# A depthwise convolution as TensorE products: pairs of channels on the two row halves of the array

## The chip, the cores and the metric

The kernel runs on all 8 cores of one Trainium2 chip, one image of the batch on each core. The time is the device time of the slowest core in microseconds. Before the change the median of three runs is 1357.92 us (1356.86 to 1361.80). Numbers from inside the kernel come from one profiled execution, read on its slowest core.

## The reference

The input is x of 8 x 64 x 256 x 256 in float32. For each image:

```python
x = conv1x1(x, w_in) + b_in                    # 64 -> 256 channels
xp = x cut into patches of 8 x 8
xp = irfft2(rfft2(xp) * fft_filter)            # a circular filter per channel, patch by patch
x = depthwise_conv7x7(x, w_dw) + b_dw          # 'SAME', per channel
x = gelu(x, approximate=False)
y = conv1x1(x, w_out) + b_out                  # 256 -> 64 channels
```

Both middle steps are linear in each channel by itself. For each channel they can be merged into one matrix (called composite here) that takes an 8 x 8 patch to the 14 x 14 pixels that it reaches.

## The kernel before, in words

There are three stages, one after the other on each core.

The first stage (`conv_in_beside_composites`) computes the first convolution and, beside it, the composites of all 256 channels. The hidden activations and the composites go to DRAM, in groups of four channels.

The second stage (in `composites_applied_then_conv_out`) is the one that the change touches. A hidden channel lies as 128 partitions (a block of 16 x 8 pixels: two patches, one above the other, the upper patch on partitions 0 to 63 and the lower on 64 to 127) by 16 x 32 blocks. Each of its 256 channels is done so:

- SP loads the group's hidden values (`load_h`, L514) and its raw composites (`load_e`, L509) into rings of three slots. It goes through the groups in order: for group k it issues the load of h for k + 2, the load of the composites for k + 3, and then stores group k's Gelu outputs (`store_g`: four small copies at L522, each behind its channel's Gelu, then five stores at L527).
- ScalarE splits the composites: it casts them to a rounded high part `ehi` (`composite_hi`, L653), four casts a group, two groups ahead of its own Gelus, one cast ahead of each Gelu. The Gelu of a channel (L673) waits for TensorE (`mm_done`), reads PSUM and writes `g`.
- VectorE splits the hidden values into `hi` (L748) and `lo` (L756), in a ring of four channels (`V_SLOTS`), and computes the low part of the composites `elo` (L722) in between, one part per channel, for the next group.
- TensorE (`product`, L599) multiplies. Each product is high x high, low x high or high x low, for each of two horizontal block shifts (dx), so `terms` has six entries; each channel's output lies in two PSUM banks (b = 0, 1), and there are four such channel buffers (`BUFS`).

A channel has products of two kinds. The "over" products take all 128 partitions of the input block to the 128 outputs of the block that is offset by half a patch row; there are 12 for each channel (6 terms x 2 banks). The rest of a patch's reach falls outside that block and is taken by products on 64 partitions: `under` (partitions 64 to 127 of the even channel, 48 outputs) and `above` (partitions 0 to 63 of the odd channel, 128 outputs). Those are issued alternately for a pair of channels, 12 of each, after the over products of both. For each pair of channels these are 24 products on 128 partitions and 24 on 64.

TensorE waits, before the over products of channel c, for `h_lo` at c + 1 (its values are split), for `e_lo` (the group's composites are split) and for `g_done` at c - 3 (the PSUM buffer is free). The last two products of a pair raise `mm_done` by one each. The order on each engine is that of its program; nothing is planned at run time.

The third stage loads the Gelu outputs back and computes the last convolution (L634), with a first part kept in SBUF (`direct`).

Of the kernel before, what the change touches and what calls it, by code (L numbers as in the profile page):

```python
# [33 lines left out]
BLK_Y, BLK_X = 2 * PATCH, PATCH  # L34
PX = BLK_Y * BLK_X
ROWS_R = PATCH + SPREAD
GRP = 4
# [5 lines left out]
def real(ap):  # L43

    return ap.bitcast(F32R)

def wait(eng, sem, count):

    if count > 0:  # L50
        eng.wait_ge(sem, count)
# [347 lines left out]
def composites_applied_then_conv_out(nc, sems, b_in_r, b_dw_r, e_dram, h_dram, h_last, w_out_t, b_out_c, g_dram, y):  # L399
# [6 lines left out]

    GROUPS, _, STORED, _, BX = h_dram.shape
    BY = STORED + 1
    C, D = w_out_t.shape  # L410
# [9 lines left out]
    BUFS = 4  # L420
    BESIDE = ROWS_R - BLK_Y
# [3 lines left out]
    OVER_AT, BESIDE_AT = (0, BESIDE), (BLK_Y, BESIDE - BLK_Y)  # L425
# [3 lines left out]
    V_SLOTS = 4  # L429
# [23 lines left out]
    with ExitStack() as ctx:  # L453
# [7 lines left out]
        n = Stage(nc, sems, mem, "sp")  # L461
# [16 lines left out]
        zero = n.sem("zero")  # L478
        h_hi, h_lo = n.sem("h_hi"), n.sem("h_lo")
        e_hi, e_lo = n.sem("e_hi"), n.sem("e_lo")  # L480
        mm_done, g_done = n.sem("mm_done"), n.sem("g_done")
        g_stored = [n.sem(f"g_stored{i}") for i in range(2)]
        direct_put = [n.sem(f"direct_put{i}") for i in range(2)]
# [13 lines left out]
        def window(q):  # L497

            c0 = 1 if q % BLK_X < HALO else 0
            if q < DIRECT:  # L500
                return direct[:, :, q, :, c0:c0 + BX]
            i, l = divmod(q - DIRECT, LOAD)
            return graw[:, i % SLOTS, :, l, :, c0:c0 + BX]
# [81 lines left out]
        @block.tensor  # L585
        def _(pe):

            def product(c, b, parts, at, rows, down, dx, e, v, start, stop):

                k, j = divmod(c, GRP)  # L590
                split = SPLIT_T[c % 2]
                t0, t1 = ((0, split), (split, TY))[b]
                first = AT[c % 2] if b == 0 else BANK
                bank = ps[:, c % BUFS, first:first + (t1 - t0) * TROW].rearrange("p (t c) -> p t c", c=TROW)
                r0, r1 = max(t0 - down, 0), min(t1 - down, BY)
                c0, cols = ((PAD, BX), (0, TROW))[dx]
                at += j * E_ROWS
                weights = e[parts, k % E_SLOTS, dx].rearrange("p j r x -> p (j r x)")
                return pe.matmul(bank[0:rows * BLK_X, r0 + down - t0:r1 + down - t0, 0:cols],  # L599
                                 real(weights[:, at * BLK_X:(at + rows) * BLK_X]),  # L600
                                 real(v[parts, c % V_SLOTS, r0:r1, c0:c0 + cols]), start=start, stop=stop,
                                 skip_group_check=True)

            terms = [(dx, e, v) for dx in (1, 0) for e, v in ((ehi, hi), (ehi, lo), (elo, hi))]
            pe.wait_ge(zero, 14)
            for c in range(C):
                k, j = divmod(c, GRP)
                pe.wait_ge(h_lo, c + 1)
                pe.wait_ge(e_lo, 4 * (k + 1))
                wait(pe, g_done, c - BUFS + 1)  # L610
                for b in range(2):
                    for m, (dx, e, v) in enumerate(terms):
                        product(c, b, slice(0, 128), OVER_AT[c % 2], BLK_Y, c % 2, dx, e, v, m == 0, False)
                if c % 2 == 0:
                    continue
                for b in range(2):
                    for m, (dx, e, v) in enumerate(terms):
                        last = m == len(terms) - 1
                        under = product(c - 1, 1 - b, slice(64, 128), BESIDE_AT[0], BESIDE, 1, dx, e, v, False, last)
                        above = product(c, b, slice(0, 64), BESIDE_AT[1], BLK_Y, 0, dx, e, v, False, last)  # L620
                under.then_inc(mm_done, 1)
                above.then_inc(mm_done, 1)

            pe.wait_ge(w_split, 2)

            pe.wait_ge(g_done, C)
            for q in range(STEPS):

                pe.wait_ge(g_lo, q + 1)
                wait(pe, y_out[q % 2], (q - NB) // 2 + 1)  # L630
                big, rest = ghi[:, q % HI_SLOTS], window(q)
                terms = [(f, a, v) for f in range(KH) for a, v in ((0, big), (1, big), (0, rest))]
                for i, (f, a, v) in enumerate(terms):
                    mm = pe.matmul(y_ps[0:D, q % NB].rearrange("p (t c) -> p t c", c=BX),  # L634
                                   real(w_parts[:, f, a]), real(v[:, f]), start=i == 0, stop=i == len(terms) - 1)
                mm.then_inc(y_done, 1)
# [10 lines left out]
        @block.scalar  # L647
        def _(act):
            def composite_hi(k, d, half):
                act.wait_ge(e_loaded[k % E_SLOTS], DMA * (k // E_SLOTS + 1))  # L650
                wait(act, mm_done, (k - E_SLOTS + 1) * GRP)
                comp = eraw[64:128, k % E_SLOTS, :, :, REACH[d]].rearrange("p r c x -> p c r x")
                act.copy(real(ehi[64 * half:64 * half + 64, k % E_SLOTS, d, :,  # L653
                                  PATCH * half:PATCH * half + SPREAD, 0:comp.shape[3]]), comp).then_inc(e_hi, 1)

            AHEAD = E_SLOTS - 1

            act.wait_ge(zero, 14)
            for k in range(AHEAD):
                for part in range(4):  # L660
                    composite_hi(k, part % 2, 1 - part // 2)
            act.wait_ge(b_loaded, 2 * DMA)
            for c in range(C):
                k, j = divmod(c, GRP)
                if k + AHEAD < GROUPS:
                    composite_hi(k + AHEAD, j % 2, 1 - j // 2)
                if j == 0:

                    wait(act, g_stored[k % 2], G_DMAS * DMA * (k // 2))
                    wait(act, direct_put[k % 2], GRP * DMA * (k // 2))  # L670

                act.wait_ge(mm_done, c + 1)
                act.activation(g[:, k % 2, j],  # L673
                               ps[:, c % BUFS, AT[c % 2]:AT[c % 2] + TY * TROW].rearrange("p (t c) -> p t c", c=TROW)[:, :, 0:TX],
                               ACT.Gelu, bias=b_dw[:, c:c + 1]).then_inc(g_done, 1)

            act.wait_ge(w_loaded, 2 * DMA)
            for q in range(STEPS + LAG):
                if q < STEPS:

                    if q < DIRECT:
                        for sem in direct_put:
                            act.wait_ge(sem, GRP * DMA * GROUPS // 2)
                    elif q >= STEPS - LOAD:
                        act.wait_ge(last_loaded[q % LOAD], DMA * KH)
                    else:
                        i = (q - DIRECT) // LOAD
                        act.wait_ge(gelu_loaded[i % SLOTS], DMA * KH * (i // SLOTS + 1))
                    wait(act, y_done, q - HI_SLOTS + 1)
                    act.copy(real(ghi[:, q % HI_SLOTS]), window(q)).then_inc(g_hi, 1)  # L690
                if q >= LAG and (q - LAG) % 2 == 0:
                    src, dst = put_y(act, q - LAG)
                    act.activation(dst, src, ACT.Identity, bias=bias[:, 0:1]).then_inc(y_out[0], 1)  # L693
# [22 lines left out]
        def _(dve):  # L716
# [21 lines left out]
            for c in range(C):  # L738
                k, j = divmod(c, GRP)
                if j == 0:  # L740
                    dve.wait_ge(h_loaded[k % H_SLOTS], DMA * (k // H_SLOTS + 1))
                    dve.wait_ge(h_put, k + 1)
                src = h[:, k % H_SLOTS, :, j, :]
                big, rest = (t[:, c % V_SLOTS, :, PAD:PAD + BX] for t in (hi, lo))
                in_bias = b_in[:, c:c + 1]

                wait(dve, mm_done, c - V_SLOTS + 1)
                dve.tensor_scalar(real(big), src, in_bias, None, ALU.add).then_inc(h_hi, 1)  # L748
                if c == 0:
                    for part in range(4):  # L750
                        composite_lo(0, part % 2, 1 - part // 2)
                if k + 1 < GROUPS:
                    composite_lo(k + 1, j % 2, 1 - j // 2)

                dve.wait_ge(h_hi, c + 1)
                dve.scalar_tensor_tensor(real(rest), src, in_bias, big, ALU.add, ALU.subtract).then_inc(h_lo, 1)  # L756
# [84 lines left out]
```

## Time and profile before

| what | value |
|---|---|
| median of 3 runs | 1357.92 us |
| the profiled execution's own time | 1365.34 us |
| its span, slowest core (core 7) | 1363.5 us |
| spans of the 8 cores | 1347.3 to 1363.5 us |
| TensorE busy / weight loads / VectorE / ScalarE | 88% / 77% / 68% / 54% |
| products (of these in the second stage) | 10000 (6144) |
| second stage, first to last product | 409.5 to 1090.7 us |

The profile gives, for each engine, when an instruction began and how long it took, and for an idle time what ended it. A share of busy time is an average: products are pipelined, the next begins while the last is still under way, so a busy TensorE can have free steps between the starts of its products. The starts show these. PEclk is the granted clock as a share of full speed.

### The profile page before, as it was taken

The numbers are of one execution on the slowest core, as the hardware profiler recorded it, in microseconds if no ns is written. First come the engines' busy times: TensorE is split into PE (matmuls) and PEld (weight loads), VectorE is DVE, ScalarE is ACT, GpSimd is POOL, SyncE is SP. The second block draws the span as 40 slices with busy tenths as digits, with TensorE's granted clock in tenths as the row PEclk, the third lists the DMA queues.
The fourth block names the chain that finished last, engine by engine and source line by source line (L and its number), as shares of the span: only waits on it lengthen the run. The fifth ranks groups of instructions, "written<-read, shape, count | busy, mean of one in ns | idle before, by whom it ended". The sixth has DMA issues, their size and how long they took to land.

```text
span 1363.5 us, 25423 instructions; the slowest of 8 cores (1347.3 to 1363.5 us)
## 1 busy us (share of the span) xinstructions
PE 1202.9 (88%) x10000; PEld 1050.3 (77%) x10000; DVE 930.4 (68%) x1283; ACT 738.8 (54%) x1006; POOL 23.6 (2%) x73
## 2 busy tenths in 40 slices
PE   2988998899949999999999999999999968877776
PEld 2988988899949999998989999998988933333332
DVE  4757676667656666666666666766666569988887
ACT  2645564556534445444454444544444478877776
POOL 0000000000010000000000000000000000000000
PEclk8988998899979999999999999999999989989999
DMA  8499999899895878877878777887887679999994
GB/s 180 110 268 286 244 279 271 234 269 268 239 258 142 226 207 228 225 206 209 216 202 223 219 207 212 226 226 203 210 211 200 176 261 328 325 324 316 323 330 95
DMA packets 249308, 319.85 MB, mean 235 GB/s; under 512 B 15116, under 2 KB 195942, under 8 KB 242150
## 3 DMA queue, kind: packets, MB, share of 16 engines
q1 hardware_dynamic: 249190, 318.22, 84.2%
q8 instruction: 80, 1.31, 0.4%
q14 instruction: 38, 0.31, 0.1%
HBM read 156.42 MB, written 153.09 MB: 227 GB/s over the span
## 4 chain that ended last, share of the span: by engine, by line
PE 32%; DMA 19%; DVE 9%; issue 4%; ACT 4%; SPq 3%; ACTq 0%; DVEq 0%
PE out_ps L599 28%; DMA sp_eraw<-composites 14%; PE out_ps L634 4%; DMA y<-h_last 3%; DVE h_last L769 3%; DVE out_graw L766 3%; SPq L527 3%; ACT out_ghi L690 2%; ACT sp_ehi L653 1%; DVE sp_elo L722 1%; DVE sp_lo L756 1%; ACT sp_g L673 1%; DVE out_direct L766 1%; DMA sp_b_dw<-b_dw_r 1%; SPq L522 0%
## 5 line engine op out<-in xcount | busy, mean ns | idle before, releaser
L599 PE MATMUL out_ps<-sp_hi,sp_ehi 128*128 128x272 f32 (+9 forms) x2048 | 513.2, 311 | 36.9 <-DVE sp_lo L756 36.8
L599 PE MATMUL out_ps<-sp_lo,sp_ehi 128*128 128x272 f32 (+9 forms) x2048 | 495.6, 296 | 0.0
L599 PE MATMUL out_ps<-sp_hi,sp_elo 128*128 128x272 f32 (+9 forms) x2048 | 494.3, 296 | 0.0
L599 PEld LDWEIGHTS out_ps<-sp_hi,sp_ehi 128*128 128x128 f32 (+2 forms) x2048 | 326.3, 174 | 76.3 <-issue 41.0
L599 PEld LDWEIGHTS out_ps<-sp_hi,sp_elo 128*128 128x128 f32 (+2 forms) x2048 | 337.2, 175 | 0.0
L599 PEld LDWEIGHTS out_ps<-sp_lo,sp_ehi 128*128 128x128 f32 (+2 forms) x2048 | 335.8, 175 | 0.0
L653 ACT CAST sp_ehi<-sp_eraw 64x448 fp32r<-64x448 f32 (+1 forms) x256 | 135.5, 531 | 331.6 <-DMA sp_eraw<-composites 326.9
L634 PE MATMUL out_ps<-out_ghi,out_w_parts 128*64 128x512 f32 x512 | 169.3, 412 | 60.5 <-DVE out_graw L766 48.4
L748 DVE TENSOR_SCALAR sp_hi<-sp_h,sp_b_in 128x512 fp32r<-128x512 f32 x256 | 124.1, 485 | 131.0 <-DMA sp_h<-hidden 109.4
L673 ACT ACTIVATE sp_g<-out_ps,sp_b_dw 128x561 f32<-128x561 f32 x256 | 186.6, 730 | 47.8 <-PE out_ps L599 41.8
L722 DVE TENSOR_TENSOR sp_elo<-sp_eraw,sp_ehi 64x448 fp32r<-64x448 f32 (+1 forms) x256 | 144.1, 564 | 97.0 <-ACT sp_ehi L653 92.7
L756 DVE SCALAR_TENSOR_TENSOR sp_lo<-sp_h,sp_b_in,sp_hi 128x512 fp32r<-128x512 f32 x256 | 193.0, 754 | 8.3
L238 PE MATMUL in_psx<-in_w_hi,in_xsplit 128*128 128x256 f32 x512 | 143.7, 309 | 38.5 <-DVE in_h_first L313 16.7
L634 PEld LDWEIGHTS out_ps<-out_ghi,out_w_parts 128*64 128x64 f32 x512 | 62.9, 138 | 139.6 <-DVE out_graw L766 91.6
L766 DVE TENSOR_TENSOR out_graw<-out_graw,out_ghi 128x1024 fp32r<-128x1024 f32 x112 | 136.0, 1226 | 27.1 <-ACT out_ghi L690 26.2
L238 PEld LDWEIGHTS in_psx<-in_w_hi,in_xsplit 128*128 128x128 f32 x512 | 102.2, 200 | 43.1 <-issue 23.8
L239 PE MATMUL in_psx<-in_w_lo,in_xsplit 128*128 128x256 f32 x512 | 134.5, 291 | 0.0
L690 ACT CAST out_ghi<-out_graw 128x1024 fp32r<-128x1024 f32 x112 | 113.1, 1058 | 0.7
L693 ACT ACTIVATE h_last<-out_ps,out_bias 64x512 f32<-64x512 f32 x64 | 82.7, 1292 | 54.5 <-PE out_ps L634 38.4
L239 PEld LDWEIGHTS in_psx<-in_w_lo,in_xsplit 128*128 128x128 f32 x512 | 102.5, 200 | 0.0
L265 PE MATMUL in_tp<-in_wdw_mov,in_tap_tab 128*128 128x192 f32 (+2 forms) x784 | 101.8, 284 | 0.0
L265 PEld LDWEIGHTS in_tp<-in_wdw_mov,in_tap_tab 128*128 128x128 f32 x784 | 98.7, 203 | 0.2
(55 smaller groups left out, 1099.6 us busy)
## 6 DMA issues: line engine op xcount, KB each, us to landing
sp_h<-hidden SPq DMA_DIRECT2D x64, 960.0 KB, 9.6
out_graw<-gelu SPq DMA_DIRECT2D x54, 1056.0 KB, 13.7
hidden<-in_h_first SPq DMA_DIRECT2D x64, 512.0 KB, 5.1
hidden<-h_last SPq DMA_DIRECT2D x56, 512.0 KB, 6.9
gelu<-sp_g SPq DMA_DIRECT2D x64, 363.0 KB
gelu<-sp_g SPq DMA_DIRECT2D x64, 330.0 KB
in_xs<-x SPq DMA_DIRECT2D x32, 512.0 KB, 8.2
y<-h_last SPq DMA_DIRECT2D x16, 1024.0 KB, 14.7
```

The source lines that it names most:

```text
L238: pe.matmul(out, lhs, real(whi[:, :]), start=True, stop=False)
L239: mm = pe.matmul(out, lhs, real(wlo[:, :]), start=False, stop=True)
L265: mm = pe.matmul(tp[a % 2][:, at // BANK, at % BANK:at % BANK + wide], real(tap_tab[:, (X * 2 * ROWS + t) * 2 * PATCH:][:, 0:128]), real(w ...
L599: return pe.matmul(bank[0:rows * BLK_X, r0 + down - t0:r1 + down - t0, 0:cols], real(weights[:, at * BLK_X:(at + rows) * BLK_X]), real(v[p ...
L634: mm = pe.matmul(y_ps[0:D, q % NB].rearrange("p (t c) -> p t c", c=BX), real(w_parts[:, f, a]), real(v[:, f]), start=i == 0, stop=i == len ...
L653: act.copy(real(ehi[64 * half:64 * half + 64, k % E_SLOTS, d, :, PATCH * half:PATCH * half + SPREAD, 0:comp.shape[3]]), comp).then_inc(e_h ...
L673: act.activation(g[:, k % 2, j], ps[:, c % BUFS, AT[c % 2]:AT[c % 2] + TY * TROW].rearrange("p (t c) -> p t c", c=TROW)[:, :, 0:TX], ACT.G ...
L690: act.copy(real(ghi[:, q % HI_SLOTS]), window(q)).then_inc(g_hi, 1)
L722: dve.tensor_tensor(real(elo[64 * half:64 * half + 64, k % E_SLOTS, d, :, PATCH * half:PATCH * half + SPREAD, 0:cols]), comp, ehi[64:128, ...
L748: dve.tensor_scalar(real(big), src, in_bias, None, ALU.add).then_inc(h_hi, 1)
L756: dve.scalar_tensor_tensor(real(rest), src, in_bias, big, ALU.add, ALU.subtract).then_inc(h_lo, 1)
L766: dve.tensor_tensor(real(window(q)), window(q), ghi[:, q % HI_SLOTS], ALU.subtract).then_inc(g_lo, 1)
```

## The change

A pair of channels is now one step of TensorE's loop, and all its products are on 64 partitions. What was one product over 128 partitions is two, one for each half of the partitions, and both add into the same PSUM bank. So that the halves never add into one bank at the same time, the lower half first works on the even channel and the upper half on the odd one; then they swap, behind a new semaphore `half_done`, which counts the finished first passes of each bank. The `under` and `above` products follow as before. For each pair there are 72 products on 64 partitions. The waits of both channels are now made at the pair's start (`h_lo` at c + 2, `g_done` at c - 2), and the counts of `mm_done` that ScalarE and VectorE wait for are rounded to pairs.

```diff
+        half_done = n.sem("half_done")
...
+            LOWER, UPPER = slice(0, 64), slice(64, 128)
             pe.wait_ge(zero, 14)
-            for c in range(C):
-                k, j = divmod(c, GRP)
-                pe.wait_ge(h_lo, c + 1)
-                pe.wait_ge(e_lo, 4 * (k + 1))
-                wait(pe, g_done, c - BUFS + 1)
+            for c in range(0, C, 2):
+
+                pe.wait_ge(h_lo, c + 2)
+                pe.wait_ge(e_lo, 4 * (c // GRP + 1))
+                wait(pe, g_done, c + 2 - BUFS)
                 for b in range(2):
                     for m, (dx, e, v) in enumerate(terms):
-                        product(c, b, slice(0, 128), OVER_AT[c % 2], BLK_Y, c % 2, dx, e, v, m == 0, False)
-                if c % 2 == 0:
-                    continue
+                        low = product(c, b, LOWER, OVER_AT[0], BLK_Y, 0, dx, e, v, m == 0, False)
+                        high = product(c + 1, b, UPPER, OVER_AT[1], BLK_Y, 1, dx, e, v, m == 0, False)
+                    low.then_inc(half_done, 1)
+                    high.then_inc(half_done, 1)
+                for b in range(2):
+
+                    pe.wait_ge(half_done, 2 * c + 2 * (b + 1))
+                    for dx, e, v in terms:
+                        product(c + 1, b, LOWER, OVER_AT[1], BLK_Y, 1, dx, e, v, False, False)
+                        product(c, b, UPPER, OVER_AT[0], BLK_Y, 0, dx, e, v, False, False)
                 for b in range(2):
                     for m, (dx, e, v) in enumerate(terms):
                         last = m == len(terms) - 1
-                        under = product(c - 1, 1 - b, slice(64, 128), BESIDE_AT[0], BESIDE, 1, dx, e, v, False, last)
-                        above = product(c, b, slice(0, 64), BESIDE_AT[1], BLK_Y, 0, dx, e, v, False, last)
+                        under = product(c, 1 - b, UPPER, BESIDE_AT[0], BESIDE, 1, dx, e, v, False, last)
+                        above = product(c + 1, b, LOWER, BESIDE_AT[1], BLK_Y, 0, dx, e, v, False, last)
                 under.then_inc(mm_done, 1)
                 above.then_inc(mm_done, 1)
...
-                act.wait_ge(mm_done, c + 1)
+
+                act.wait_ge(mm_done, c + 2 - c % 2)
...
-                wait(dve, mm_done, c - V_SLOTS + 1)
+
+                wait(dve, mm_done, (c - V_SLOTS) // 2 * 2 + 2)
```

## Rows read from the trace of the kernel before

**Rows 1.** busy by stretch: engines, granted clock, DMA share, GB/s; the second stage

```profile
409.00:1095.00 686.00, 665.25 (x6144) 625.86 (x6144) 442.53 (x764) 319.52 (x505) 18.11 (x61) 0.99 0.77 208
```

**Rows 2.** waits, 430 to 1060 us: us in total, times, longest

```profile
ACT sp_ehi L653 <- DMA sp_eraw<-composites: 304.3, 59, 8.2
...
ACT sp_g L673 <- PE out_ps L599: 18.3, 20, 2.5
...
PE out_ps L599 <- DVE sp_lo L756: 16.2, 16, 2.1
```

**Rows 3.** timeline of TensorE, a pair without stalls: start us, us, instruction

```profile
718.43 0.40 PE L599 MATMUL out_ps<-sp_hi,sp_ehi 128*128 128x272 f32 x1
...
718.66 0.30 PE L599 MATMUL out_ps<-sp_lo,sp_ehi 128*128 128x272 f32 x1
...
721.55 0.29 PE L599 MATMUL out_ps<-sp_hi,sp_elo 128*128 128x256 f32 x1
...
721.77 0.42 PE L599 MATMUL out_ps<-sp_hi,sp_ehi 64*48 64x306 f32 x2
...
721.96 0.38 PE L599 MATMUL out_ps<-sp_lo,sp_ehi 64*48 64x306 f32 x2
...
723.25 0.36 PE L599 MATMUL out_ps<-sp_hi,sp_elo 64*48 64x224 f32 x2
...
723.55 0.40 PE L599 MATMUL out_ps<-sp_hi,sp_ehi 128*128 128x272 f32 x1
```

**Rows 4.** timeline of ScalarE: one loop, and the first and last leading cast

```profile
437.98 0.58 ACT L653 CAST sp_ehi<-sp_eraw 64x448 fp32r<-64x448 f32 x1 [4.10 <-DMA sp_eraw<-composites]
...
618.39 0.58 ACT L653 CAST sp_ehi<-sp_eraw 64x448 fp32r<-64x448 f32 x1 [6.43 <-DMA sp_eraw<-composites]
...
621.62 0.73 ACT L673 ACTIVATE sp_g<-out_ps,sp_b_dw 128x561 f32<-128x561 f32 x1
...
622.88 0.73 ACT L673 ACTIVATE sp_g<-out_ps,sp_b_dw 128x561 f32<-128x561 f32 x1
...
627.36 0.58 ACT L653 CAST sp_ehi<-sp_eraw 64x448 fp32r<-64x448 f32 x1 [3.75 <-DMA sp_eraw<-composites]
...
640.19 0.58 ACT L653 CAST sp_ehi<-sp_eraw 64x448 fp32r<-64x448 f32 x1 [7.34 <-DMA sp_eraw<-composites]
...
1067.34 0.58 ACT L653 CAST sp_ehi<-sp_eraw 64x448 fp32r<-64x448 f32 x1 [5.08 <-DMA sp_eraw<-composites]
```

**Rows 5.** timeline of the SP queue: the load of the composites

```profile
630.18 0.83 SPq L509 DMA_DIRECT2D sp_eraw<-composites  x1
```

**Rows 6.** weight loads of L599 by shape: count, busy us, mean ns, idle before

```profile
L599 PEld LDWEIGHTS out_ps<-sp_hi,sp_ehi 64*128 64x128 f32 x512 | 95.6, 187 | 0.0
...
L599 PEld LDWEIGHTS out_ps<-sp_hi,sp_ehi 64*48 64x48 f32 x512 | 61.4, 120 | 20.1 <-issue 20.1
```

**Rows 7.** timeline, TensorE and VectorE behind the cast at 618.39

```profile
620.47 0.40 PE L599 MATMUL out_ps<-sp_hi,sp_ehi 128*128 128x272 f32 x1 [0.46 <-DVE sp_lo L756]
...
621.38 0.75 DVE L756 SCALAR_TENSOR_TENSOR sp_lo<-sp_h,sp_b_in,sp_hi 128x512 fp32r<-128x512 f32 x1
```

**Rows 8.** timeline of TensorE behind longer idle times

```profile
706.82 0.40 PE L599 MATMUL out_ps<-sp_hi,sp_ehi 128*128 128x272 f32 x1 [1.81 <-DVE sp_lo L756]
...
713.32 0.40 PE L599 MATMUL out_ps<-sp_hi,sp_ehi 128*128 128x272 f32 x1
...
760.74 0.40 PE L599 MATMUL out_ps<-sp_hi,sp_ehi 128*128 128x272 f32 x1 [1.33 <-DVE sp_lo L756]
...
1048.64 0.40 PE L599 MATMUL out_ps<-sp_hi,sp_ehi 128*128 128x272 f32 x1 [2.05 <-DVE sp_lo L756]
```

**Rows 9.** busy by stretch, behind the start at 706.82 (clock after POOL)

```profile
707.80:711.20 3.40, 3.40 (x18) 3.40 (x17) 2.97 (x6) 2.09 (x4) 0.00 (x0) 0.50 0.32 83
```

**Rows 10.** timeline of TensorE, the end of the second stage

```profile
1055.13 0.40 PE L599 MATMUL out_ps<-sp_hi,sp_ehi 128*128 128x272 f32 x1
...
1090.63 0.36 PE L599 MATMUL out_ps<-sp_hi,sp_elo 64*48 64x224 f32 x2
```

## The prediction

> **What bounds the kernel now.** I read the three stages first, then the waits of the second one, then TensorE's instructions one by one, and last the loads that its helpers wait for.
>
> The second stage (from 409 to 1095 us) is the only one the change touches. TensorE is busy in 665 of its 686 us, at a granted clock of 0.99, with the DMA engines at 0.77 [rows 1]. That looks like a stage bound by TensorE, and it is the reading to distrust. In the waits of the middle of the stage, ScalarE waits 304.3 us for the raw composites (59 waits, about 5 us in each group of four channels), while it waits for TensorE for only 18.3 us, and TensorE waits for VectorE for 16.2 us [rows 2]. So two things of nearly one length run side by side: TensorE's own work, and a loop through ScalarE, the SP queue and a load.
>
> TensorE's work: a pair of channels takes 5.12 us (718.43 to 723.55) [rows 3]. It is 24 products on all 128 partitions, then 24 on 64, issued as 12 side-by-side pairs. After its first step the full part has 22 steps in 2.89 us (718.66 to 721.55), 131 ns each. The half part has 10 steps between 721.96 and 723.25, 129 ns for each pair. The remainder is at the two seams: 0.22 us from the last full product to the first half one and 0.19 to the next; then 0.30 to the next full one and 0.23 after that [rows 3].
>
> The loop: ScalarE does the first cast of a group at 618.39, and its fourth Gelu ends at 623.61 (622.88 + 0.73), so 5.22 us [rows 4]. SP then issues the last stores, the load of the hidden rows and, at 630.18, the load of the composites, 6.57 us after that Gelu [rows 5]. That load lets the cast at 640.19 begin, 10.01 us later [rows 4]. That is 21.80 us for two groups (the composites are loaded two groups ahead, so even and odd groups form two loops), 10.9 per group. Over the stage, 59 spacings of such casts take 629.4 us (437.98 to 1067.34), 10.67 us each [rows 4]; TensorE alone would need 2 x 5.12 = 10.23. TensorE is in the loop only where ScalarE waits for it: 18.3 us of 629 [rows 2]. Two interleaved loops mean that a delay in one group counts half in the mean spacing. So a TensorE that is never late gains 18.3 / 2 = 9.2 us here, and no more, however fast it is.
>
> **The change part by part.**
>
> *Pair products on 64 partitions instead of full ones (removes the seams).* 24 full products become 48 on 64 partitions, in 24 side-by-side pairs of the same columns (272 or 256). I take a pair at what a full product costs, 131 ns, since the pairs seen now cost the same per column as full products do. No seam is left, as everything is on 64 partitions: 24 x 0.131 + 12 x 0.129 = 4.69 us against 5.12, so 0.43 less for each pair of channels and 55 us in all if TensorE set the time. It doesn't: this is worth at most the 9.2 us above, plus the tail. From 1055.13 to the last product at 1090.63 [rows 10] no composites are waited for, seven pairs at 5.1: 7 x 0.42 = -2.9 us.
>
> What a pair of 128-column loads costs is not in the trace. A 128-column load on 64 partitions lasts 187 ns and one of 48 columns 120 [rows 6]: 0.84 ns a column, so 107 and 40 ns of loading. One after the other they would be 147, more than the 129 of a step: they overlap. So from below a slot is 131 ns. If both shared one path at the least rate that those steps allow (176 columns in 129 ns), 256 columns would take 188 ns: the upper end, +1.37 us on each pair of channels. I take 131.
>
> *The waits on half_done.* Each stands at least 6 slots (0.8 us) behind the products that it waits for, and a product lasts 0.30 us [rows 3]: nothing. From above it holds up what is left of the last product, under 0.3 us a pair; were that so, everything queued behind it on TensorE would stand, and 0.13 of the 0.43 would remain.
>
> *Both channels are awaited before the pair starts (h_lo at c + 2).* This is the part that costs. Behind a late load TensorE, which waits for the first channel only, starts at 620.47, 2.08 us after the cast at 618.39 [rows 4, 7]. The second channel is ready at 622.13 (621.38 + 0.75), 3.74 us after the cast [rows 7]; TensorE doesn't wait for that now, it has 12 products to do first. After the change it begins the group at cast + 3.74, and works 2 x 4.69 + 0.2 until its last product is out: cast + 13.3. ScalarE's third Gelu of the next group stands 3.23 us behind that group's cast (621.62 against 618.39) [rows 4], so it waits whenever the spacing is under 10.1 us. Of the 59 spacings 25 are (they alternate: 8.97 from 618.39 to 627.36, then 12.83 to 640.19 [rows 4]); they are short by 24.4 us in sum. Today's wait is 18.3 [rows 2]. The difference counts half: +3.0 us. Bounds: from below -9.2 (ScalarE never waits); from above the whole 1.66 us of the later start in each of the 25, 25 x 1.66 / 2 = +20.8.
>
> Queued behind the waiting product is all of TensorE; the Gelus wait for that, and behind the Gelus SP's stores and the next two loads. The g_done wait (now c - 2 at the pair's start) is on Gelus over by cast + 2.6, before cast + 3.74: nothing. VectorE's and ScalarE's new mm_done counts name the same end of a pair as before: nothing.
>
> *The clock.* TensorE will stand still longer in each group: 10.67 - 9.38 against 10.67 - 10.23. Now it starts again at 706.82 after 1.81 us of idleness, and the following 3.4 us run at a granted clock of 0.50 (the 1.2 GHz level): that pair ends at 713.32, 6.50 us instead of 5.12, so 1.38 lost [rows 8, 9]. There are four such stretches between 430 and 1060 us, each behind an idle time of 1.7 to 2.1 us (the last behind 2.05, at 1048.64); the one of 1.33 us, at 760.74, has none [rows 8]. After the change the idle time is the spacing less 9.6; 21 of 59 spacings exceed 11.3. That is 17 more falls, 23.5 us of TensorE's time, half of it 11.7 in the loop if every one reaches a Gelu. Part of it meets slack, so I take +8; from below 0 (no fall, or all in slack), from above 23.5.
>
> **Sum:** +3.0 + 8 - 2.9 = +8.1 us. On the profiled execution's 1365.34 that gives 1373.4; the runs' median, 1357.92, stands 7.4 under that execution and carries the forecast: 1366 us.
>
> **Rivals.**
>
> A, the loop sets the time and the clock falls: the sum, 1366, with 1359 to 1378 as its own range. For it: ScalarE's 304 us of waiting for the load. Against: the share of falls that meets slack isn't measured.
>
> B, the same without more falls: +3.0 - 2.9, 1358. For it: no stretch of the trace shows TensorE in this shorter rhythm. Against: the four falls.
>
> C, a faster TensorE evens the loop, ScalarE no longer waits: -9.2 - 2.9, 1346. For it: TensorE is busy in 665 of 686 us [rows 1], and in pairs like that of rows 3 it waits for nothing. Were the loop short throughout, the whole -55 would come, 1303; against that stand the 59 waits.
>
> D, the other size: two full-width loads hinder each other. From a slot of about 155 ns TensorE has 2 x 5.27 = 10.5 a group and decides. At 160 ns it is 10.8, plus some 0.4 where the late start meets short spacings: 64 x 0.53, 1392. At 188 ns it is 12.1: 64 x 1.45 = +93, 1451. Were the halves not side by side at all, which is the change not doing what it says, 24 x 0.131 more on each of 128 pairs: +400. Against all three: the overlap in rows 3 and 6.
>
> The skill (TensorEngine Tiling, Key Properties) has the row tiles load and multiply in parallel; by that D falls away, and the trace agrees for 48 beside 128 columns only.
>
> **How the numbers follow.** A 0.38, B 0.25, C 0.19 (0.03 of it for the full gain), D 0.18. Range 1346 to 1392: it holds A, B, the edge of C and the mild half of D. A difference of 0.5% (6.8 us) is about what these runs can tell from none. Slower by over that: D and over half of A, 0.42. Faster: C and little else, 0.20. Within: B and the rest of A, 0.38.
>
> **What would show it.** A pair of channels without a stall in 4.69 us from first product to first product, equal steps of 131 ns, no step of 0.2 at a seam. TensorE's idle time behind VectorE's lo near 1.2 us a group instead of 0.3, and its start 3.74 us behind the cast. The cast spacing still at 10.7. More slices below full clock in the second stage. Wrong, if the spacing drops below 10.5 (the loop was not the bound), or if the slot is over 150 ns.

## The result and the profile after

The changed kernel takes 1380.31 us (median of 4 runs, 1374.19 to 1392.13) against 1359.86 us (4 runs, 1356.86 to 1368.33) before: ratio 1.0128, 95% interval 1.0079 to 1.0178. Repeated later on another occasion the ratio was 1.0127 (1.0083 to 1.0171). The forecast was 1366 us, slower by 8: the direction and the range (1346 to 1392) hold, the size does not: it is 17 us by the ratio and 20 us by the medians, twice to two and a half times the forecast. The ratios here and below are taken over the fast runs alone, and so differ from the quotient of the medians (here 1.0150).

The second stage by stretches, with the columns of [rows 1]; the span of this profiled execution is 1379.6 us on its slowest core (core 5):

```profile
409.00:1110.00 701.00, 632.88 (x9190) 623.28 (x9186) 437.83 (x755) 317.42 (x503) 17.60 (x61) 0.97 0.77 202
```

TensorE has 9190 products here instead of 6144, yet it is busy for less time, 632.9 us instead of 665.3, in a stage that is longer. It does its work faster and stands still more. The granted clock fell from 0.99 to 0.97.

TensorE's timeline over one pair of channels without a stall (each row is two side-by-side products, "x2", started 1 to 11 ns apart); it answers to [rows 3]:

```profile
604.37 0.30 PE L600 MATMUL out_ps<-sp_hi,sp_ehi 64*128 64x272 f32 x2
604.51 0.30 PE L600 MATMUL out_ps<-sp_lo,sp_ehi 64*128 64x272 f32 x2
...
607.38 0.30 PE L600 MATMUL out_ps<-sp_hi,sp_elo 64*128 64x256 f32 x2
607.51 0.32 PE L600 MATMUL out_ps<-sp_hi,sp_ehi 64*48 64x306 f32 x2
607.66 0.31 PE L600 MATMUL out_ps<-sp_lo,sp_ehi 64*48 64x306 f32 x2
...
608.97 0.29 PE L600 MATMUL out_ps<-sp_hi,sp_elo 64*48 64x224 f32 x2
609.08 0.30 PE L600 MATMUL out_ps<-sp_hi,sp_ehi 64*128 64x272 f32 x2
```

24 slots in 3.14 us (604.37 to 607.51), 131 ns each, although each loads two sets of 128 columns. No step of 0.2 us is left where the shapes change: 0.13 into the last part, 0.11 out of it. The pair takes 4.71 us, against 5.12 before. TensorE's own gain is there in full.

The waits between 430 and 1060 us, with the columns of [rows 2] and on the same core as there (core 7):

```profile
ACT sp_ehi L662 <- DMA sp_eraw<-composites: 283.6, 57, 8.3
...
PE out_ps L600 <- DVE sp_lo L767: 62.9, 33, 4.5
...
ACT sp_g L683 <- PE out_ps L600: 49.8, 35, 3.2
```

ScalarE waits for the composites nearly as before (283.6 us, 304.3 in [rows 2]). TensorE's waits for VectorE's `lo` are 62.9 us instead of 16.2, and ScalarE's waits for TensorE, which the forecast had put at the root of the cost, rose from 18.3 to 49.8. Core 7 is the one with the most of these; in the mean of the eight cores they rose from 12.9 to 36.0 us, and TensorE's waits for `lo` from 15.9 to 58.0.

One late load on core 5, from the timelines of ScalarE, TensorE and VectorE and the stretch of lowered clock:

```profile
671.74 0.57 ACT L662 CAST sp_ehi<-sp_eraw 64x448 fp32r<-64x448 f32 x1 [7.01 <-DMA sp_eraw<-composites]
...
674.72 0.75 DVE L767 SCALAR_TENSOR_TENSOR sp_lo<-sp_h,sp_b_in,sp_hi 128x512 fp32r<-128x512 f32 x1
...
675.52 0.40 PE L600 MATMUL out_ps<-sp_hi,sp_ehi 64*128 64x272 f32 x2 [2.74 <-DVE sp_lo L767]
...
676.50:679.90 3.40, 3.40 (x36) 3.40 (x34) 2.76 (x5) 0.45 (x1) 0.29 (x1) 0.50 0.78 83
...
681.72 0.31 PE L600 MATMUL out_ps<-sp_hi,sp_ehi 64*128 64x272 f32 x2
...
686.65 0.73 ACT L683 ACTIVATE sp_g<-out_ps,sp_b_dw 128x561 f32<-128x561 f32 x1 [1.24 <-PE out_ps L600]
```

The cast is late (671.74), the second channel's `lo` ends at 675.47, and TensorE starts at 675.52, 3.78 us behind the cast: before, it was 2.08 [rows 4, 7]. It has been idle for 2.74 us. At 676.5 its granted clock falls to 0.50 (1.2 GHz) for 3.4 us, so the pair takes 6.20 us (675.52 to 681.72) instead of 4.71. The third Gelu of the next group then waits 1.24 us for TensorE: without the 1.49 us that the pair lost, it would not have waited. With it wait the stores and the load that stand behind it in the loop.

The same reading over all eight cores, from the instruction times in the traces. The legs are those of the forecast: first cast to the end of the fourth Gelu; from there to the issue of the load; from there to the cast that it releases. The legs are means over 58 groups; the time of a group is the spacing of TensorE's starts from group 2 to group 60. A fall is a stretch of lowered clock between 430 and 1065 us.

| mean of 8 cores | before | change | again |
|---|---|---|---|
| second stage, first to last product, us | 679.7 | 696.6 | 698.3 |
| group of four channels, us | 10.61 | 10.95 | 10.98 |
| ScalarE's leg, us | 5.44 | 5.82 | 5.84 |
| SP queue's leg, us | 5.21 | 5.35 | 5.42 |
| the load's leg, us | 10.64 | 10.69 | 10.67 |
| falls of the clock per core | 2.1 | 10.8 | 11.4 |

### The profile page after: what moved, and what is told of

Read it like the earlier page. It is cut to its first block, busy times and chain, and to the rows that moved or that the text cites. A ratio compares the mean times of both kernels' runs of the same rounds, so it can differ in the third digit from the quotient of the medians.

```text
span 1379.6 us, 31439 instructions; the slowest of 8 cores (1363.3 to 1379.6 us)
## 1 busy us (share of the span) xinstructions
PE 1167.4 (85%) x13072; PEld 1045.9 (76%) x13072; DVE 931.3 (68%) x1283; ACT 738.2 (54%) x1006; POOL 23.0 (2%) x73
## 4 chain that ended last, share of the span: by engine, by line
DMA 25%; PE 14%; DVE 10%; SPq 8%; ACT 7%; issue 7%; ACTq 0%; POOL 0%; DVEq 0%
DMA sp_eraw<-composites 22%; PE out_ps L600 10%; SPq L528 6%; PE out_ps L643 4%; DVE h_last L780 3%; DVE out_graw L777 3%; ACT sp_g L683 3%; ACT sp_ehi L662 2%; ACT out_ghi L700 2%; DVE sp_lo L767 1%; DMA y<-h_last 1%; DVE sp_elo L732 1%; SPq L515 1%; SPq L523 1%; DVE out_direct L777 1%
## 5 line engine op out<-in xcount | busy, mean ns | idle before, releaser
L600 PE MATMUL out_ps<-sp_hi,sp_ehi 64*128 64x272 f32 (+9 forms) x3072 | 474.8, 302 | 90.1 <-DVE sp_lo L767 89.9
L600 PE MATMUL out_ps<-sp_lo,sp_ehi 64*128 64x272 f32 (+9 forms) x3072 | 469.6, 299 | 0.0
L600 PE MATMUL out_ps<-sp_hi,sp_elo 64*128 64x272 f32 (+9 forms) x3072 | 468.3, 298 | 0.0
L600 PEld LDWEIGHTS out_ps<-sp_hi,sp_ehi 64*128 64x128 f32 (+1 forms) x3072 | 308.0, 183 | 99.6 <-DVE sp_lo L767 75.8
L600 PEld LDWEIGHTS out_ps<-sp_hi,sp_elo 64*128 64x128 f32 (+1 forms) x3072 | 308.8, 184 | 0.0
L600 PEld LDWEIGHTS out_ps<-sp_lo,sp_ehi 64*128 64x128 f32 (+1 forms) x3072 | 308.8, 184 | 0.0
```

## Experiments

### The later start alone

```diff
-                pe.wait_ge(h_lo, c + 1)
-                pe.wait_ge(e_lo, 4 * (k + 1))
-                wait(pe, g_done, c - BUFS + 1)
+                if c % 2 == 0:
+                    pe.wait_ge(h_lo, c + 2)
+                    pe.wait_ge(e_lo, 4 * (k + 1))
+                    wait(pe, g_done, c + 2 - BUFS)
```

> The kernel before, its products unchanged; only TensorE's waits are those of the change: both channels' split values (h_lo at c + 2) and the free buffers (g_done at c - 2) are awaited at the pair's start. Theory 1 (the later start feeds a loop of ScalarE, SP queue and load): TensorE starts a group 3.7 us behind the leading cast instead of 2.1 and still works 10.23 us on it, so ScalarE waits at spacings under 10.8 us; +12 to +22 us against before, ratio 1.009 to 1.016, as slow as the change itself. Theory 2 (what costs is in the 64-partition products or their semaphores): within 5 us of before.

Measured: 1393.30 us against 1371.36, ratio 1.0112 (1.0053 to 1.0171). Waits of its slowest core:

```profile
ACT sp_g L674 <- PE out_ps L599: 43.2, 33, 2.5
...
PE out_ps L599 <- DVE sp_lo L757: 34.6, 29, 2.2
```

The old products with the new waits are as slow as the change. The start is never under 3.78 us behind the cast on any core, ScalarE waits 43.2 us for TensorE (18.3 before; 48.5 against 12.9 in the mean of the cores), its leg is 6.02 us in the mean, and the group takes 10.97. So the waits at the pair's start suffice for the cost, and the 64-partition products aren't needed for it. The falls are 4.6 a core here, so fewer than half as many as in the change, with TensorE busier.

### The 64-partition products with the channels awaited one by one

The halves now work on the two banks of one channel, and swap there, behind `half_done` as in the change; the odd channel's first products stand 6 slots behind the even one's.

```diff
-                pe.wait_ge(h_lo, c + 2)
...
-                        low = product(c, b, LOWER, OVER_AT[0], BLK_Y, 0, dx, e, v, m == 0, False)
-                        high = product(c + 1, b, UPPER, OVER_AT[1], BLK_Y, 1, dx, e, v, m == 0, False)
+                for ch in (c, c + 1):
+                    pe.wait_ge(h_lo, ch + 1)
...
+                        low = product(ch, 0, LOWER, OVER_AT[ch % 2], BLK_Y, ch % 2, dx, e, v, m == 0, False)
+                        high = product(ch, 1, UPPER, OVER_AT[ch % 2], BLK_Y, ch % 2, dx, e, v, m == 0, False)
```

> All products on 64 partitions as in the change, but the halves work on the two banks of one channel (lower half on bank 0, upper on bank 1, later swapped), first for the even channel, then for the odd one, and each channel is awaited by itself; the odd one is needed 6 slots (0.8 us) after the even one. Theory 1: the start is 2.1 us behind the cast when nothing else is late, the second channel's wait makes it an effective 2.95; most of the change's cost goes: within 6 us of before, ratio 0.995 to 1.005, pair of channels at 4.7 us without stalls. Theory 2 (the 64-partition products cost): as the change, ratio 1.010 to 1.016.

Measured: ratio 1.0053 (1.0017 to 1.0089). That is just above the upper edge of what theory 1 gave (1.005), which its interval holds, and under all that theory 2 gave. A pair without stalls takes 4.70 us, the start is 2.06 us behind the cast at the least, ScalarE's leg 5.50 us in the mean, the SP leg 5.23 and the group 10.73. With the start back, over half of the cost is gone, with the same products and shapes. What is left came with 6.4 falls a core. But even a pair that is 8% shorter brings no gain: TensorE isn't what the group waits for.

### The composites' load out of the loop

The load moves one group ahead in the SP queue, in the change and in the kernel before:

```diff
-                if k + E_SLOTS < GROUPS:
-                    load_e(k + E_SLOTS)
+                if k + E_SLOTS + 1 < GROUPS:
+                    load_e(k + E_SLOTS + 1)
```

with one more `load_e(E_SLOTS)` ahead of the loop. In the change:

> The change, with the composites' load issued one group earlier in the SP queue (the ring has room: the slot is free by then). Theory 1: the load leaves the loop, ScalarE's 300 us of waiting for it go, groups come near TensorE's 9.4 us (9.5 to 9.9): 50 to 75 us under the change, ratio to before 0.95 to 0.975. Theory 3 (the rival: the DMA engines' throughput sets the group time, and an earlier load only queues earlier): no change, ratio 1.008 to 1.016.

Measured: ratio 0.9930 (0.9900 to 0.9960). This is a miss for both theories: the gain over the change is 2%, not the 4 to 6 expected, and more than none. Groups take 10.44 us in the mean. The waits of its slowest core between 430 and 1040 us show what came next:

```profile
ACT sp_g L684 <- PE out_ps L601: 308.2, 116, 8.0
DVE sp_hi L760 <- DMA sp_h<-hidden: 117.8, 42, 7.4
...
PE out_ps L601 <- DVE sp_lo L768: 43.3, 31, 4.1
```

ScalarE no longer waits for the composites at all, it waits for TensorE. But VectorE waits 117.8 us for the hidden values, up to 7.4 at a time, and TensorE still waits for VectorE: this points to a second strand of the loop, through the other load, nearly as long as the first. The experiment with both loads early tests it. In the kernel before:

> The kernel before with the same earlier load. Theory 1: groups at TensorE's own 10.23 us instead of 10.65, 25 us less, ratio 0.978 to 0.985; e3 is faster than e4 by 30 us or more, so the change is worth its seams once the loop is gone. Theory 3: no change, ratio 0.998 to 1.003.

Measured: ratio 0.9791 (0.9738 to 0.9844), as theory 1 had it. Groups take 10.31 us in the mean, near TensorE's 10.23, with 0.5 falls a core. What was expected of the change beside it was wrong: with this load early the change is slower than the kernel before (0.9930 against 0.9791), not 30 us faster, as its 9.4 us a group ran into the second strand. The kernel before, at 10.23 us a group, hardly meets that: TensorE waits for `lo` 2.9 us there in the mean of the cores, and 40.5 in the change.

### Both loads out of the loop

```diff
-                if k + H_SLOTS - 1 < GROUPS:
-                    load_h(k + H_SLOTS - 1)
+                if k + H_SLOTS < GROUPS:
+                    load_h(k + H_SLOTS)
```

with one more `load_h(H_SLOTS - 1)` ahead of the loop, on top of the earlier composites. In the change:

> The change, with both loads of a group (composites and hidden values) one group earlier in the SP queue. In the change with the composites alone earlier, VectorE still waited 118 us for the hidden values and groups took 10.4 us. Theory 1 (what is left is the same kind of loop, now through VectorE and the load of the hidden values): both gone, groups at TensorE's own 9.6 us (two pairs at 4.81), 50 to 70 us under before, ratio 0.950 to 0.963. Rival (the DMA engines' throughput keeps the groups at 10.4 us): ratio 0.990 to 0.996 as with the composites alone.

Measured: 1297.81 us against 1375.94, ratio 0.9467 (0.9412 to 0.9521), a little under the range. Its page's chain of waits, and the stretch of its second stage:

```profile
PE 50%; DVE 6%; DMA 6%; issue 4%; ACT 2%; SPq 0%; ACTq 0%; DVEq 0%
```

```profile
409.00:1020.00 611.00, 606.32 (x9150) 605.52 (x9152) 447.99 (x765) 317.45 (x503) 17.62 (x61) 0.99 0.85 232
```

TensorE is busy in 606 of 611 us and holds half of the chain (14% in the change, where the DMA held 25%). Groups take 9.55 us in the mean, and the DMA engines carry 232 GB/s instead of 202: so their throughput did not set the group time in the change. In the kernel before:

> The kernel before with both loads of a group one group earlier, the partner of the change with both loads early. Theory 1 (with the loads out of the loop TensorE's own work sets the second stage): groups at 10.23 us, as with the composites alone early, ratio 0.976 to 0.984, no clock falls but at the stage's ends; the distance to the change with both loads early is then the seams, 64 x (10.23 - 9.5) = 47 us. Rival (the earlier load of the hidden values gave the change its gain by itself): ratio 0.955 or below, groups under 10.2 us.

Measured: ratio 0.9793 (0.9742 to 0.9844), as theory 1 had it. Its stretch:

```profile
409.00:1060.00 651.00, 646.20 (x6051) 610.21 (x6052) 448.66 (x765) 319.44 (x508) 17.58 (x61) 0.99 0.86 219
```

On all eight cores a group takes 10.227 us, without scatter: twice the 5.11 of a pair. The second load brought nothing more here, since TensorE's own work was already the bound. So with both loads early the change is worth 655.9 - 612.5 = 43.4 us of the second stage (means of 8 cores, first to last product), where the seams of 64 groups at 2 x 0.41 would make 52. Groups at 9.55 us instead of 9.41 account for the difference. 0.08 of these 0.14 us are in nearly every group: one of its two pairs takes 4.79 us in the median on every core, with a first step of 0.22 us (617.23 to 617.45 on core 7). What that step waits for is not shown. On the whole kernel the medians are 1345.19 and 1297.81 us, taken on two occasions; by the ratios (0.9467 and 0.9793) the change gains 3.3% when both loads are early.

### The two together

The products of the second experiment with both loads early:

> All products on 64 partitions, each channel's halves on its own two banks (the second channel is awaited by itself, 0.8 us into the pair), and both loads one group earlier. Theory 1: pairs at 4.70 us, groups at 9.4 us, ratio 0.942 to 0.957, at or below the change with both loads early. Rival (throughput of the DMA engines): 0.99.

Measured: 1297.82 us, ratio 0.9444 (0.9384 to 0.9503). That is in the expected range. It can't be told from the change with both loads early by this measurement; groups take 9.49 us against 9.55.

### Filling the idle time

A `filler` is a product whose result the pair overwrites.

```diff
+                pe.wait_ge(h_lo, c + 1)
...
+                if c % GRP == 0:
+                    for _ in range(4):
+                        filler(c, LOWER)
+                        filler(c + 1, UPPER)
                 pe.wait_ge(h_lo, c + 2)
```

> The change, with four pairs of filler products (8 products of 256 columns on 64 partitions, 0.45 us a group, into the PSUM buffers that the pair is about to overwrite) ahead of each group's first pair, between the wait for the first channel and that for the second: they fall into TensorE's idle time when the load is late, and split it. Theory 1 (the clock's falls are the part of the cost that the forecast sized too small): falls between 430 and 1065 us go from about 11 a core to 6 or fewer, and the time is 4 to 12 us under the change's in the same call, although TensorE has 0.45 us more work a group. Rival (falls are only a sign of idle time and cost nothing in a loop that waits for loads): falls fewer or not, the time is that of the change or up to 10 us more.

Measured: ratio 1.0156 (1.0093 to 1.0220); the change itself on the same occasion, for which this was on record:

> The change itself, for comparison on the same chip in the same call: ratio to before 1.010 to 1.016, about 11 falls a core in the second stage.

gave 1.0127 (1.0083 to 1.0171). The falls went from 11.4 to 6.3 a core, nearly the 6 expected. The time did not drop by the 4 to 12 us: it is the change's within the intervals, which is what the rival gave. Groups take 10.92 us against 10.98, with half a microsecond more work in each. This does not decide it: fewer falls may have paid for the fillers' own time, or neither mattered.

## Why the prediction was right or wrong

**The pair without seams, 4.69 us**: measured 4.70 to 4.71, slots of 131 ns. Two loads of 128 columns side by side cost nothing more, so rival D (they hinder each other) is out. The waits on `half_done` cost nothing either, as the 24 slots in 3.14 us include them. Right.

**TensorE is not the bound**: right. The -55 us that the pair is worth by itself didn't come; the experiments with both loads early show 43.4 of them.

**The start at cast + 3.74**: 3.78 at the least on every core. The time was right; what it costs by itself is less clear than the forecast's +3.0. ScalarE's leg beyond its 5.22 us adds up to 34.9 us a core over the 58 groups, against 12.8 before. In the legs with no fall of the clock since the cast before them it is 13.2 us against 8.6, half of the difference +2.3. With the old, longer pair the same wait costs 1.1% by itself, as the first experiment shows, and with fewer falls.

**The falls**: five times as many was forecast (21 against 4 on the core of [rows 8]). There were 12 on that core, and 10.8 a core against 2.1. The cast spacings over 11.3 us came as forecast, 20.9 a core, but only 13.5 groups a core began behind an idle time of 1.7 us or more, and in 10.0 of these the clock fell. The idle time that the forecast took, the spacing less 9.6, was too long. The legs behind a fall hold 21.7 us a core beyond their 5.22, against 4.2 before, half of the difference +8.8, where the forecast took +8. That the size fits is in part luck: half as many falls came in addition as forecast, each with twice as much beside it. And a leg behind a fall is also one behind a late load, so not all of this is the clock's. A fall lengthens its pair by 1.48 us (1.38 before). If no leg is charged with more than that, 12.8 us are left of the 21.7, and 2.2 of the 4.2; by this estimate the falls themselves are at most +5.3, and the rest belongs to the later start. The row at 686.65 shows one wait that the fall made; the filler experiment did not separate the two. The forecast's two terms add up to what was measured, +11.0, but their shares are not shown to be 3 and 8.

**The end of the stage**: -2.9 was forecast for the last seven pairs. They took 34.9 us instead of 36.8 in the mean of the cores, -1.9: right in direction, a third too large.

**The step that failed** is the sum: it took the SP queue's and the load's legs (6.57 and 10.01 us in the forecast's example) as given, and so let the loop grow by 3.0 + 8 only. Over the groups of the legs the cast spacing grew from 10.64 to 10.92 us, 16.2 us in 58 groups. ScalarE's leg, the only one that the forecast let move, grew by 0.38 us, and 58 x 0.38 / 2 = 11.0: what was forecast. The SP queue's leg grew by 0.14 and the load's by 0.05, together 5.5 us; nothing in the forecast said so. With the 11.0 they make up the whole growth of the spacing. The whole stage grew by 16.9 us, where the forecast had 8.1. The two legs are 5.5 of the 8.8 us between them. The rest is outside these 58 groups: there the stage lost 0.7 us instead of gaining 2.9, as the last groups start later behind their casts (2.3 us for group 62). In the SP queue's leg the issues of the five stores are together 0.12 us longer, and that of the hidden values' load, ahead of the composites', 0.04. In the first experiment, with the old products, and in the second one with its 64-partition products, that leg stayed at 5.19 and 5.23, so it isn't the number of products; why it is longer in the change (5.35, 5.42) and with the fillers (5.35) is open.

Of the rivals, B (no more falls, 1358) is refuted by the count of falls. C (a gain where the loop is short) didn't come in the change, but became true as soon as the loads were moved. A is the mechanism that the runs bear out, and its own range (1359 to 1378) still missed: 1380.31 lies 2 us above it, because of the step above.

The Trainium skill (TensorE: Matmul & The Clock Gate, Part 3, The mechanism) puts the starts of tiles in different row groups about 4 ns apart. The trace agrees: 1 to 11 ns between the two products of a slot, 4 in the median, in the pair at 604.37.

## What to carry to other kernels

An engine that is busy 97% of a stage can still have next to no say in its time: look for who waits on a load in nearly every iteration, follow that load back to the instruction that its issue stands behind, and add up the legs. If the loop's length per iteration is near the busy engine's, a faster engine gains only the waits that it causes in the loop, and a wait moved earlier can cost more than the speed gives. Here the change made the kernel 1.3% slower. Two lines in the order of an issuing queue, each a load one group earlier into a ring that had room but for short waits, are worth 2.1% by themselves, and with them the same change gains 3.3% more: 5.3% together.

## What the runs showed of the hardware

A pair that starts behind an idle time takes 4.81 us instead of 4.71, and that is the median of a group's first pair on every core of the change: most groups begin with a stall. The 0.1 us lies in the first step. Its weights' load and its product both begin at 675.52, while the load for the product at 604.37 begins 0.11 us ahead of it, at 604.26, beside running products. The timeline of TensorE behind the idle time at 675.52 shows the step, 0.24 us against the 0.14 of 604.37 to 604.51:

```profile
675.76 0.30 PE L600 MATMUL out_ps<-sp_lo,sp_ehi 64*128 64x272 f32 x2
```

A product on all partitions and two side by side on half of them cost the same 131 ns a slot; what the mix of both cost in each pair of channels was the two changes between them, 0.41 us together (5.11 against 4.70).

The load of a group's composites, 0.2 MB, takes about 10.6 us from issue to use with 0.98 MB of hidden values ahead of it in the same queue. That holds whether groups take 10.6 or 11.0 us. The experiments moved its place in the queue and found that this set the time; its size they left alone.
